# Writing each attention score tile two or three times into its PSUM bank

### What does this kernel compute?

```python
attn = jnp.einsum('bhqd,bhkd->bhqk', q, k) * scale
attn = jax.nn.softmax(attn, axis=-1)
out = jnp.einsum('bhqk,bhkd->bhqd', attn, v)
# in the local network
def l2norm(t):
    return t / jnp.clip(jnp.linalg.norm(t, axis=-1, keepdims=True), 1e-12)
```

### What does the change do?

The score matmul is issued several times with the same operands into the same bank, each with start=True, so that each issue overwrites the same result; only the last one signals. Tiles for exponentials get 2 issues each; in the last two groups of an attention 3, 2, 3, 2. Tiles for maxima ahead of an attention get 3. The tiles for maxima inside an attention keep 1. In the local network the lower bound of the squared norms is now taken by a maximum over pairs (sum, 1e-24) instead of a scalar operation.

```diff
+ISSUES = (2, 2, 2, 2)
+ISSUES_LAST = (3, 2, 3, 2)
+ISSUES_AHEAD = 3
...
+        sq2 = sb("sq2", [128, 2, LH, 2])
...
+                step(nc.vector.memset(sq2[:, :, :, :], 1e-24))
...
-                            r = mm(o[:, :], *score_operands(n, s), start=True, stop=True)
+                            for _ in range(ISSUES_AHEAD):
+                                r = mm(o[:, :], *score_operands(n, s), start=True, stop=True)
...
-                            mm(bank[i % 3][:, :], *score_operands(n, s), start=True, stop=True).then_inc(a_mm, 1)
+                            for _ in range(ISSUES_AHEAD if l == 0 and n < 2 else 1):
+                                r = mm(bank[i % 3][:, :], *score_operands(n, s), start=True, stop=True)
+                            r.then_inc(a_mm, 1)
...
-                            mm(bank[(3, 4, 6)[v % 3]][:, :], kst[rows_k, n, pair, t * 128:(t + 1) * 128],
-                               qst[rows_k, n, pair, :], start=True, stop=True).then_inc(s_mm, 1)
+                            for _ in range((ISSUES if n + 2 < NU else ISSUES_LAST)[k]):
+                                r = mm(bank[(3, 4, 6)[v % 3]][:, :], kst[rows_k, n, pair, t * 128:(t + 1) * 128],
+                                       qst[rows_k, n, pair, :], start=True, stop=True)
+                            r.then_inc(s_mm, 1)
...
-                            link(nc.vector.tensor_reduce(a, by_head(sqr[m % 2]), axis=AX.X, op=ALU.add))
-                            ts(a, a, 1e-24, None, ALU.max).then_inc(f_ss, 1)
+                            link(nc.vector.tensor_reduce(sq2[:, m % 2, :, 0], by_head(sqr[m % 2]), axis=AX.X, op=ALU.add))
+                            nc.vector.tensor_reduce(a, sq2[:, m % 2, :, :], axis=AX.X, op=ALU.max).then_inc(f_ss, 1)
```

### What does the profiler show before the change?

The page is one execution under the profiler, slowest core; times in us unless marked ns, Lnnn a source line. Parts: engine busy times, 40 slices in busy tenths (PEclk is TensorE's granted clock), DMA queues, the critical chain, the costliest instruction groups (busy, mean ns, idle before and its releaser), DMA issues. The chain is left out here.

```text
span 3094.5 us, 40220 instructions
## 1 busy us (share of the span) xinstructions
PE 2470.3 (80%) x13102; PEld 1186.1 (38%) x13102; DVE 1722.4 (56%) x3824; ACT 1704.2 (55%) x3827; POOL 546.3 (18%) x699
## 2 busy tenths in 40 slices
PE   2789877878689987777878897878787898787777
PEld 1227412535323732253532462235452255224444
DVE  1754574656383466456547346564746735657473
ACT  0464365766355435666726543576663643577574
POOL 0112102121021211313001121130301122012120
PEclk9789677898887967889878896799997879799898
DMA  5201210000110121000011021000002012100000
GB/s 198 64 26 46 56 42 1 1 1 4 54 42 21 46 56 42 1 1 1 5 54 42 23 72 48 23 1 1 1 8 67 26 50 72 32 12 1 1 1 31
DMA packets 95302, 98.43 MB, mean 32 GB/s; under 512 B 12864, under 2 KB 79680, under 8 KB 94656
## 3 DMA queue, kind: packets, MB, share of 16 engines
q1 hardware_dynamic: 90992, 87.32, 9.5%
q0 software_dynamic: 4096, 8.40, 1.0%
HBM read 52.03 MB, written 42.86 MB: 31 GB/s over the span
## 5 line engine op out<-in xcount | busy, mean ns | idle before, releaser
L1240 ACT ACTIVATE stage_memory<-banks 128x512 f32<-128x512 f32 x1024 | 543.5, 598 | 344.7 <-PE banks L874 341.8
L1577 DVE TENSOR_REDUCE mx<-banks 128x1 f32<-128x512 f32 x896 | 561.0, 684 | 195.1 <-PE banks L861 193.8
L890 PE MATMUL banks<-stage_memory 128*16 128x512 f32 x2048 | 334.4, 732 | 81.6 <-ACT stage_memory L1256 81.2
L874 PE MATMUL banks<-stage_memory 51*128 51x512 bf16 x1024 | 366.8, 452 | 33.0 <-ACT stage_memory L1240 33.0
L861 PE MATMUL banks<-stage_memory 48*128 48x512 bf16 x896 | 343.1, 467 | 47.8 <-DMA stage_memory<-scr_parts 25.2
L1343 ACT ACTIVATE stage_memory<-banks,lm,nrm 128x192 f32<-128x192 f32 (+1 forms) x512 | 249.1, 513 | 0.2
L1743 POOL TENSOR_TENSOR rs<-ve,mhalf 128x4 f32<-128x4 f32 x49 | 49.7, 1016 | 1029.1 <-DVE ve L1416 1027.0
L1769 POOL TENSOR_TENSOR stage_memory<-stage_memory,tab 128x512 f32<-128x512 f32 x128 | 162.7, 1272 | 352.7 <-ACT stage_memory L1301 332.4
L1687 DVE TENSOR_REDUCE lm<-banks 128x4 f32<-128x768 f32 (+1 forms) x128 | 112.5, 879 | 147.9 <-PE banks L1070 147.6
L861 PEld LDWEIGHTS banks<-stage_memory 48*128 48x128 bf16 x896 | 64.7, 98 | 322.7 <-DVE mx L1577 173.9
L1611 DVE TENSOR_TENSOR stage_memory<-stage_memory,banks 128x352 f32<-128x352 f32 (+1 forms) x144 | 78.9, 548 | 160.8 <-PE banks L953 62.0
(11 more groups left out here) (227 smaller groups left out, 4763.3 us busy)
## 6 DMA issues: line engine op xcount, KB each, us to landing
stage_memory<-scr_parts SPq DMA_DIRECT2D x256, 96.0 KB, 2.6
scr_parts<-stage_memory SPq DMA_DIRECT2D x34, 384.0 KB, 2.6
scr_parts<-stage_memory SPq DMA_DIRECT2D x34, 256.0 KB, 2.9
stage_memory<-scr_x SPq DMA_DIRECT2D x24, 256.0 KB, 3.3
mw<-in_moe_w SPq DMA_DIRECT2D x1, 4900.0 KB, 21.4
scr_parts<-stage_memory SPq DMA_DIRECT2D x34, 128.0 KB, 2.8
scr_y<-stage_memory SPq DMA_DIRECT2D x8, 448.0 KB, 3.0
fw<-in_ffn_w SPq DMA_DIRECT2D x1, 3114.0 KB, 27.8
```

The costliest lines, as they stand in the source:

```text
L874: mm(bank[(3, 4, 6)[v % 3]][:, :], kst[rows_k, n, pair, t * 128:(t + 1) * 128], qst[rows_k, n, pair, :], start=True, stop=True).then_inc(s ...
L890: r = mm(bank[5][32 * hh:32 * hh + 16, :], vaug[u][:, t, GRP * g + hh, :], pt[(v + k) % PTB], start=(t == 0), stop=(t == NT - 1))
L1240: fn(pt[v % PTB], bank[(3, 4, 6)[v % 3]][:, :], ACT.Exp, scale=float(DH) ** -0.5) \
L1577: nc.vector.tensor_reduce(mx[n % 2][:, c:c + 1], bank[i % 3][:, :], axis=AX.X, op=ALU.max).then_inc(a_mx, 1)
```

### How long did it take before?

| | before |
|---|---|
| median of three runs | 3062.68 us (3058.15 to 3077.71) |
| the profiled execution | 3096.2 us, span 3094.5 us |
| PE busy | 2470.3 us (80%) |
| DVE busy | 1722.4 us (56%) |
| ACT busy | 1704.2 us (55%) |
| mean granted TensorE clock | 0.848 |

### Did it help?

Change in run time: +9.9%.

The median is 3369.8 us (3355.89 to 3392.0, four runs) against 3061.4 us before (four runs): a ratio of 1.099 (95% interval 1.094 to 1.104), 308 us slower. The profiled execution took 3360.2 us, span 3358.5 us; the mean granted clock is 0.841, where it was 0.848. In the page's 40 slices the lowest clock was 6 tenths before, not 5 as said above; now it is 5. Every ratio here compares fast runs alone, while the medians and ranges of the experiments take in the few slow ones.

The account below looks back on a forecast made before the run. The prediction took TensorE's clock to set the pace where the change acts. Its terms, 68 + 32 - 20 = 80 us less, gave 2985 us, between 2905 and 3065 us 8 times in 10, with 0.72 for faster by over 1%.

Parts of the forecast that it names:

- gaps cost the clock, and the issues fill the gaps: Last groups of an attention: TensorE's gaps while waiting for banks seem to cost it the clock; extra issues fill them.
- 68 us of gain on the key tiles at half clock: If the clock holds, an estimated 85 of 256 key tiles go from about 3.6 to 2.8 us each.
- The gain ahead, "about 8 us per turn": Maxima ahead of the attentions and the norm steps among them: about 8 us less per turn, 32 us in all.
- The cost at full clock, 20 us: Key tiles at full clock: extra issues make TensorE need as much as VectorE or more; 20 us put against the gains.
- TensorE's 2.7 us per middle key tile: Middle key tile at full clock: 8 x 0.21 + 1.0 = 2.7 us for TensorE, as much as VectorE.
- The size for a last key tile, 3.1 us: Last key tile at full clock: TensorE needs 10 x 0.21 + 1.0 = 3.1 us with the extra issues.
- The rival named beforehand: Clock stays low in the same places and extra issues lengthen key tiles: about 3205 us; slower by over 1% had 0.14.
- Its price of 1.7 us per key tile at half clock: In the rival, four extra issues of 0.42 us lengthen each of 85 half-clock key tiles by 1.7 us.
- Its sum, 145 us and 3205 us: The rival's total: 85 key tiles lengthened by 1.7 us each, 145 us, giving a time of about 3205 us.
- The new lower bound in the local network does nothing: Local network: the guard by pairs swaps one tiny operation for another, with no effect on the time.

### Why was the prediction wrong?

**The main cause.** The extra issues are TensorE's own work, in order ahead of what ScalarE and VectorE wait for, and they bring no clock back. The kernel is 308 us slower (3061.4 to 3369.8 us). With the extra issues inside the attentions alone it took 3308.4 us, with those ahead of the attentions alone 3175.0 us, with the new lower bound of the local network alone 3065.4 us beside 3065.8 us. ScalarE's wait for score tiles ahead of its exponentials rose from 344.7 to 523.9 us, VectorE's ahead of its maxima from 195.1 to 288.3 us, and both engines' own times stayed (599 and 685 ns each).

**The step that failed: "gaps cost the clock, and the issues fill the gaps".** The prediction read a granted clock of 0.66 beside TensorE busy for 25.27 of 30 us, and took the idle rest for the reason; from a clock that then holds it drew 68 us of gain on the key tiles at half clock. Ahead of the first attention TensorE is now busy for 33.66 of 34.76 us, and the clock there is 0.50, as it was: a clock of 1.2 GHz with next to no gap. Over the four turns the clock of the last groups of the first attention went from 0.69 (0.81 in a second profile of the kernel before) to 0.68, that of the second stayed at 0.75. So the key tiles at half clock stayed at half clock and grew: one of the last groups from 3.66 to 4.95 us.

The trace of before held the warning. Ahead of the first attention TensorE was busy for 20.41 of 23.62 us, 86%, at 0.50; in the middle groups behind it, for 72.98 of 84.59 us, the same 86%, at 0.91 (length, TensorE's busy time, and the clock before the last two):

```profile
112.61:197.20 84.59, 72.98 (x434) 19.75 (x432) 66.98 (x114) 57.38 (x113) 16.83 (x33) 0.91 0.13 39
```

What the issues occupy bears on it. With the same number of extra issues, but of constants over all 128 rows of the array, the stretch ahead of the first attention had 0.90, with the same constants over 48 rows 0.50 again; a score product occupies 48 or 51 rows. It is not the whole reason: ahead of the second attention the issues over 128 rows left it at 0.50 for 32 us with TensorE busy for 31.19 us. What brings the clock up stays open.

The Trainium skill, in "TensorE: Matmul & The Clock Gate", section "What's actually happening", says that the gate is set by how busy TensorE has been; by the busy time of the profile this case's trace does not bear that out (0.50 at 33.66 of 34.76 us), and the measurement decides. No run here tried row counts between 51 and 128, so the number of rows is not told apart from taking the whole array instead of a half.

**The gain ahead, "about 8 us per turn", had the wrong sign.** The prediction put 32 us of gain on the maxima ahead of the attentions and the norm steps among them. With three issues the stretch ahead of the first attention grew from 23.6 to 34.8 us per turn, and that of the tiles ahead of the second from 34.4 to 48.0 us on average. Before, at 0.50, VectorE was busy there for 20.00 of 23.62 us: the low clock cost little, so there was little to win, and at half clock three issues per tile outlast VectorE's 0.69 us: twelve issues, four tiles, now take 3.70 us, 0.93 us per tile.

```profile
94.54 3.70 PE L868 MATMUL banks<-stage_memory 48*128 48x512 bf16 x12
```

Over four turns the two make 99 us of the loss (94.5 to 139.0 and 137.5 to 192.0 us).

**The cost at full clock, 20 us, was too small.** The prediction set TensorE's 2.7 us per middle key tile beside VectorE's 2.7 us and took the two to overlap. Key tiles at full clock (granted clock above 0.99), from the end of one fourth exponential to the next, take on average 3.55 and 3.76 us in the middle groups of the two attentions where they took 3.11 and 3.25 us, and 3.18 and 3.34 us in the last groups where they took 2.75 and 2.57 us. With 80, 56, 11 and 17 such key tiles that is 80 x 0.44 + 56 x 0.51 + 11 x 0.43 + 17 x 0.77 = 82 us, about half of the 168.5 us by which the attentions grew. The size for a last key tile, 3.1 us, was right (3.02 us from weighing to weighing), but it was set against half-clock tiles of 3.66 us; the kernel before had full-clock ones too, at 2.38 us.

**What was right.** The rival named beforehand, that the clock stays low in the same places, is what happened. Its price of 1.7 us per key tile at half clock was not far off (3.66 to 4.95 us in the last groups from weighing to weighing, +1.3 us; more where other steps lie between), but by luck: it took four extra issues at 0.42 us each, where a key tile of the last groups has six, which cost 0.2 us each. Its sum, 145 us and 3205 us, left out the stretches ahead and the cost at full clock. The new lower bound in the local network does nothing, as was said.

**Would a clock that follows have paid?** Not in this form. With constants over all 128 rows in place of the repeated products the attentions' clock rose to between 0.87 and 0.98, but the kernel took 3430.2 us: nothing ran beside such an issue, and at a change between 128 and 51 rows the next issue started 0.32 us after the last instead of 0.22 us. The Trainium skill, in "TensorEngine Tiling (Array Packing)", section "Key Properties", says that tiles of the array work independently and that a change of the tiling mode drains the engine; the trace agrees with the first (in the kernel before, two score products on different halves start at the same 165.38 us), and 0.32 against 0.22 us fits the second, though no trace shows the drain itself.

**What stays open.** The extra issues inside the attentions cost 8.0% by themselves, those ahead of them 3.5%, and the whole change 9.9%. Executions of the same code differ by some 40 us, and in two profiles of the kernel before the clock falls in other places; whether more than that is behind it was not settled. Why the clock rose with 128-row issues ahead of the first attention and not ahead of the second is open too.

### What carries over to other kernels?

Before adding work to hold TensorE's clock, find a stretch in the profile that is dense with that very kind of instruction and read its granted clock: before the change, score products that kept TensorE busy for 20.41 of 23.62 us had 0.50, and with TensorE busy for 33.66 of 34.76 us they still had it. Then ask which engine bounds the stretch at the low clock: where VectorE was busy for 20.0 of 23.6 us, a higher clock had little to give. And an extra issue ahead of a signal is paid in full wherever its engine is, or becomes, the one that others wait for, at the high clock as well.

### What did the runs show of the hardware that was not expected?

- The granted clock of the stretch ahead of the first attention was 0.50 with the extra issues over 48 rows and 0.90 over 128, at three issues per tile, 512 columns each, the same constants. Ahead of the second attention it stayed at 0.50 for 32 us over 128 rows too.
- The higher clock won next to no time there: 128-row issues at 0.90 took 33.63 us in the stretch where 48-row ones at 0.50 took 34.76 us.
- Switching between 128 and 51 rows costs about 0.10 us each time at full clock (0.32 less 0.22 us from start to start; the same constants over 48 rows, without a switch, kept 0.22 us).
